# Norm-qkv and attention joined into one stage, with one landing semaphore per GLU matrix

### What does this kernel compute?

```python
xm = expmap0(layer_norm(logmap0(x)) * (1 + sc_msa) + sh_msa)
q, k, v = (_to_heads(plin(xm, w, b)) for w, b in ((w_q, b_q), (w_k, b_k), (w_v, b_v)))
qt, kt, vt = logmap0(q), logmap0(k), logmap0(v)          # 16 heads of 16
scores = einsum('bhqd,bhkd->bhqk', qt, kt) / sqrt(HD)
attn = softmax(scores)
out_h = expmap0(einsum('bhqk,bhkd->bhqd', attn, vt))
attn_out = plin(_from_heads(out_h), w_o, b_o)
...
h = silu(x @ w1 * s) * (x @ w2 * s)                      # w1, w2, h1, h2, w3 ternary
h = gelu(h @ h1 * s); h = gelu(h @ h2 * s)
out = h @ w3 * s
```

### What was edited?

The two stages become one. The q tiles are turned fifth and sixth, the rest of the k tiles between the first rounds of attention; VectorE makes the high parts of the last five pairs and copies the last four to kT. Attention's rounds go token tile by token tile, and all four head groups within a tile, with the sums of all groups kept in two PSUM banks; scores have two PSUM buffers instead of three, the weights four SBUF buffers instead of three, and ScalarE copies the sums to oT. Each GLU load has a semaphore of its own: four matrices are scanned by VectorE at the end of the joined stage, g_w3 at the start of `heads_out`, where the rest of the test is done as well.

```diff
+    ORDER = (0, 1, 2, 3, NT, NT + 1, 4, 5, 6, 7)
+    ON_ACT = 6
+    HG = 4
+    N_ALL = H // HG * NT
...
-        HIGH_DVE = (5, 7, 9)
+        HIGH_DVE = (5, 6, 7, 8, 9)
+        def weights_of(n):
+            slot = n % 4
+            at = vT[:, slot, :] if slot < 2 else x[:, 2 * slot - 4:2 * slot - 2, :].rearrange("p s n -> p (s n)")
+            return at.rearrange("p (m t) -> p m t", m=HG)
+        def scores_of(n):
+            return ps[:, 2 * (n % 2):2 * (n % 2) + 2, :].rearrange("p b n -> p (b n)").rearrange("p (m t) -> p m t", m=HG)
+        def sums_of(g):
+            return ps_v[:, g // 2, g % 2 * OWN:(g % 2 + 1) * OWN]
...
             @block.tensor
                 pe.wait_ge(S["ident"], 16)
-                for i in range(TK):
+                for i in range(ON_ACT + 1):
                     turn_pair(i)
+                def scores(n):
+                    kc, g = n // HG, n % HG
+                    if n == 0:
+                        pe.wait_ge(S["used"], ON_ACT)
+                        pe.wait_ge(S["x"], NT + OT)
+                    if kc >= G:
+                        pe.wait_ge(S["used_v"], kc - G + 1)
+                    if n >= 2:
+                        pe.wait_ge(S["e"], n - 1)
+                    for m in range(HG):
+                        h = g * HG + m
+                        rows = slice(h % 2 * 64, h % 2 * 64 + 64)
+                        last = nc.tensor.matmul(scores_of(n)[:, BANK_OF[m], :], kT[rows, h // 2, kc * P:(kc + 1) * P],
+                                                qT[rows, h // 2, :], start=True, stop=True)
+                    last.then_inc(S["s"], 1)
+                scores(0)
+                scores(1)
+                turn_pair(ON_ACT + 1)
+                for n in range(N_ALL):
+                    kc, g = n // HG, n % HG
+                    pe.wait_ge(S["e"], n + 1)
+                    if n + 2 < N_ALL:
+                        scores(n + 2)
+                    if g == 0:
+                        pe.wait_ge(S["v_pool"], kc + 1)
+                        pe.wait_ge(S["pad"], 2 if kc < G else 4)
+                    for m in range(HG):
+                        last = nc.tensor.matmul(sums_of(g)[m * PAD:(m + 1) * PAD, :], vs[:, kc, g * HG + m, :],
+                                                weights_of(n)[:, BANK_OF[m], :], start=kc == 0 and g % 2 == 0, stop=kc == NT - 1 and g % 2 == 1,
+                                                skip_group_check=True)
+                    last.then_inc(S["pv"], 1)
+                    if n == 1 or n == 4:
+                        turn_pair(ON_ACT + 2 + n // 4)
...
             @block.scalar
-                for i in range(G, TK):
-                    take_pair(i - 2)
-                    if i not in HIGH_DVE:
-                        high(i)
-                take_pair(TK - 2)
-                take_pair(TK - 1)
+                take_pair(2)
+                high(4)
+                for i in range(3, ON_ACT):
+                    take_pair(i)
+                act.wait_ge(S["own_in"], 2 * PARTS - 1)
+                for n in range(N_ALL):
+                    act.wait_ge(S["s"], n + 1)
+                    if n == 2:
+                        act.wait_ge(S["v_pool"], G)
+                    if n >= 4:
+                        act.wait_ge(S["pv"], n - 3)
+                    nc.scalar.activation(weights_of(n), scores_of(n), ACT.Exp, scale=0.25 / (QSC * QSC)).then_inc(S["e"], 1)
+                act.wait_ge(S["lo"], TK)
+                act.wait_ge(S["v_pool"], NT)
+                for b in range(2):
+                    act.wait_ge(S["pv"], N_ALL - 2 + 2 * b)
+                    nc.scalar.activation(oT[:, 2 * b:2 * b + 2, :], ps_v[:, b, :].rearrange("p (g t) -> p g t", g=2),
+                                         ACT.Copy).then_inc(S["taken"], 1)
...
             @block.vector
+                def take_pair(i):
+                    dve.wait_ge(S["t"], i + 1)
+                    V.tensor_copy(across(i), ps_t[:, i % 2, :].rearrange("p (h t) -> p h t", t=P)).then_inc(S["used_v"], 1)
                 for i in range(G, TK):
                     if i in HIGH_DVE:
                         high(i)
                     if i + 2 < TK:
                         scaled(i + 2)
                     lower(i)
+                    if i > ON_ACT:
+                        take_pair(i - 1)
+                take_pair(TK - 1)
+                for i in range(4):
+                    dve.wait_ge(glu_loaded[i], 16)
+                    V.tensor_reduce(low_bits[:, i:i + 1], matrices[i].bitcast(U16)[:, :, 0::2], AX.XY,
+                                    ALU.max).then_inc(S["bits"], 1)
+                dve.wait_ge(S["bits"], 4)
...
-def attention(nc, sems, qT, kT, vs, oT, glu_weights, glu_loaded, general):
...
 heads_out, vector:
+                dve.wait_ge(w3_landed, 16)
+                V.tensor_reduce(low_bits[:, 4:5], w3.bitcast(U16)[:, :, 0::2], AX.XY, ALU.max).then_inc(S["bits"], 1)
+                V.memset(ones[:, :], 1.0).then_inc(S["bits"], 1)
                 for i in range(OT):
                     dve.wait_ge(S["o"], i + 1)
...
+                dve.wait_ge(S["bits"], 2)
+                V.tensor_reduce(any_low[:, :], low_bits[:, :], AX.X, ALU.max).then_inc(S["bits"], 1)
+                dve.wait_ge(S["bits"], 3)
+                V.tensor_scalar(is_exact[:, :], any_low[:, :], 0.5, None, ALU.is_lt).then_inc(S["bits"], 1)
...
+                dve.wait_ge(S["counted"], 1)
+                V.tensor_scalar(general[:, :], ps_bits[0:1, 0:1], P - 0.5, None, ALU.is_lt).then_inc(S["general"], 1)
...
 tail:
-        glu_loaded = stack.enter_context(nc.semaphore("glu_loaded"))
+        glu_loaded = [stack.enter_context(nc.semaphore("landed_" + name)) for name, _, _ in specs]
```

More of the change, by code:

```diff
@@ L1706, in _, with norm_attention @@
                         last.then_inc(S["t"], 1)
-def norm_qkv(nc, sems, A, w, b_kv, ident, sel, pick, x1, v_first, ada, vT, qT, kT, vs, vTq, r, spare, w_landed, late, scratch, last_in):
+def norm_attention(nc, sems, A, w, b_kv, ident, sel, pick, x1, v_first, ada, vT, qT, kT, vs, vTq, r, x, spare, w_landed, late, scratch, last_in,
+                   matrices, glu_loaded, low_bits, oT):
     G = NT // 2
@@ L1719, in norm_qkv @@
     SB = 2
+    ORDER = (0, 1, 2, 3, NT, NT + 1, 4, 5, 6, 7)
+    ON_ACT = 6
+    HG = 4
+    N_ALL = H // HG * NT
+    BANK_OF = (0, 2, 1, 3)
     with ExitStack() as stack:
@@ L1727, in norm_qkv @@
         v = [v_first, v_second]
-        x = s.sb("x_qkv", [P, SLOTS, 2 * D])
         sq = qT[:, :, :].rearrange("p h t -> p (h t)").bitcast(F32).rearrange("p (b n) -> p b n", b=SB)
@@ L1736, in norm_qkv @@
         ps_t = s.ps("ps_t", [P, 2, 2 * BANK], F16)
-        names = "turn turned own_in own_r full x sq nh floors logs roots caps alpha k_pool k_dve v_pool hi hi_v lo t used pad bias ident pick"
+        names = "turn turned own_in own_r full x sq nh floors logs roots caps alpha k_pool k_dve v_pool hi hi_v lo t used used_v pad bias ident pick s e pv taken bits"
         S = {n: s.sem("q_" + n) for n in names.split()}
@@ L1754, in twice @@
             slot = pair[i % 2][:, :, :, :]
-            if i < NT:
+            if ORDER[i] < NT:
                 return slot.rearrange("p h (r c) d -> p h r c d", c=2)[:, :, part, :, :]
@@ L1761, in doubled, with across @@
             return ap.unsqueeze(2).broadcast_to([P, H, 2, HD])
+        def across(i):
+            n = ORDER[i]
+            return kT[:, :, n * P:(n + 1) * P] if n < NT else qT[:, :, (n - NT) * P:(n - NT + 1) * P]
         def highs(i):
@@ L1860, in turn_pair @@
                     if i >= 2:
-                        pe.wait_ge(S["used"], i - 1)
+                        pe.wait_ge(S["used"], min(i - 1, ON_ACT))
+                    if i - 2 >= ON_ACT:
+                        pe.wait_ge(S["used_v"], i - 1 - ON_ACT)
                     for h in range(0, H, 2):
@@ L1914, in high @@
                         act.wait_ge(S["t"], i - 1)
-                    nc.scalar.activation(twice(i, 0), doubled(vector(i)[0]), ACT.Copy).then_inc(S["hi"], 1)
+                    nc.scalar.activation(twice(i, 0), doubled(vector(ORDER[i])[0]), ACT.Copy).then_inc(S["hi"], 1)
                 def take_pair(i):
                     act.wait_ge(S["t"], i + 1)
-                    dst = kT[:, :, i * P:(i + 1) * P] if i < NT else qT[:, :, (i - NT) * P:(i - NT + 1) * P]
+                    dst = across(i)
                     nc.scalar.activation(dst, ps_t[:, i % 2, :].rearrange("p (h t) -> p h t", t=P), ACT.Copy).then_inc(S["used"], 1)
@@ L1956, in _ @@
                 high(3)
-                for i in range(G, TK):
-                    take_pair(i - 2)
-                    if i not in HIGH_DVE:
-                        high(i)
-                take_pair(TK - 2)
-                take_pair(TK - 1)
+                take_pair(2)
[16 more added lines that the diff above has]
+                                         ACT.Copy).then_inc(S["taken"], 1)
```

(42 more changed lines are left out.)

### What does the profiler show before the change?

How to read it: one execution, slowest core, us unless ns; L and a number is a source line. 1 busy time by engine, 2 the same in 40 slices (tenths; PEclk the granted TensorE clock), 3 DMA queues, 4 the chain that set the end, 5 groups by cost and what they waited for, 6 DMA issues and landing times. The chain is left out here.

```text
span 731.7 us, 16701 instructions; the slowest of 8 cores (724.5 to 731.7 us)
## 1 busy us (share of the span) xinstructions
PE 575.8 (79%) x5976; PEld 348.6 (48%) x5976; DVE 554.5 (76%) x1132; ACT 423.7 (58%) x1168; POOL 291.2 (40%) x304
## 2 busy tenths in 40 slices
PE   5968899999977877897667888878847844376998
PEld 2545578998873322332122443325433222264886
DVE  3976668888874878899989999998882586565633
ACT  1487777777763756655773556652577924433431
POOL 0400011111111378886888999992560000001422
PEclk9978889999998999998987999999976977596999
DMA  8320000000002000000000000000499300000000
GB/s 236 92 87 3 4 3 4 4 4 4 4 4 60 0 1 0 1 0 0 0 1 0 0 1 1 0 0 1 124 288 300 85 0 0 1 0 2 1 2 15
DMA packets 13065, 24.47 MB, mean 33 GB/s; under 512 B 3248, under 2 KB 7984, under 8 KB 12976
## 3 DMA queue, kind: packets, MB, share of 16 engines
q1 hardware_dynamic: 12976, 23.34, 11.0%
HBM read 23.07 MB, written 0.26 MB: 32 GB/s over the span
## 5 line engine op out<-in xcount | busy, mean ns | idle before, releaser
L1215 POOL TENSOR_TENSOR hc<-hh,cb 128x512 f32<-128x512 f32 x126 | 164.3, 1329 | 8.8 <-DVE hh L1384 4.0
L992 PE MATMUL ps_y<-hc,ident 128*128 128x512 f32 x256 | 140.4, 642 | 10.5 <-POOL hc L1215 8.0
L1117 ACT ACTIVATE ps_a<-dt,a_neg 128x512 f32<-128x512 f32 x128 | 88.4, 690 | 47.9 <-DVE hh L1384 45.7
L500 POOL TENSOR_TENSOR hf<-og,tc 128x62 f32<-128x62 f32 (+2 forms) x66 | 21.2, 321 | 160.6 <-ACT tc L482 113.3
L1384 DVE TENSOR_TENSOR_SCAN hh<-ps_a,bx 128x512 f32<-128x512 f32 x64 | 76.0, 1210 | 10.9 <-ACT ps_a L1117 10.3
L992 PEld LDWEIGHTS ps_y<-hc,ident 128*128 128x128 f32 x256 | 46.6, 199 | 67.8 <-POOL hc L1215 50.7
L1384 DVE TENSOR_TENSOR_SCAN hh<-ps_a,state,bx 128x512 f32<-128x512 f32 x64 | 77.9, 1270 | 0.2 <-DVE bx L1333 0.2
L1333 DVE TENSOR_TENSOR bx<-uu,ps_r 128x1536 f32<-128x1536 f32 x31 | 53.7, 1733 | 1.8 <-PE ps_r L902 1.7
L1191 POOL TENSOR_TENSOR bx<-uu,b 128x512 f32<-128x512 f32 x31 | 39.4, 1272 | 28.0 <-ACT b L1104 25.3
L398 PE MATMUL ps_o<-h,wq 128*128 128x32 f16 (+3 forms) x1216 | 48.6, 178 | 0.0
L431 PE MATMUL ps_if<-h,wq 128*128 128x64 f16 (+1 forms) x1024 | 41.3, 194 | 5.4 <-DVE h L530 1.1
(11 more groups left out here) (445 smaller groups left out, 1399.7 us busy)
## 6 DMA issues: line engine op xcount, KB each, us to landing
g_h<-in_h1T SPq DMA_DIRECT2D x1, 4096.0 KB, 29.6
g_h<-in_h2T SPq DMA_DIRECT2D x1, 4096.0 KB, 36.7
w_f<-in_w_f SPq DMA_DIRECT2D x2, 1024.0 KB, 10.0
w_ada<-in_w_ada SPq DMA_DIRECT2D x1, 1536.0 KB, 6.1
xT<-in_xT SPq DMA_DIRECT2D x2, 512.0 KB, 8.0
wx<-in_Wx SPq DMA_DIRECT2D x2, 512.0 KB, 9.3
wh<-in_Wh SPq DMA_DIRECT2D x1, 1024.0 KB, 10.4
w_in<-in_w_in SPq DMA_DIRECT2D x1, 1024.0 KB, 6.7
```

What stands on the lines that cost most here:

```text
L992: nc.tensor.matmul(ps_y[:, c, :], ident[:, :], hc[:, c, :], start=False, stop=n == DS - 1, skip_group_check=True).then_inc(S["y"], 1)
L1117: nc.scalar.activation(ps_a[:, i % 2, :], dt[:, j, c, :], ACT.Exp, scale=a_neg[:, c, n:n + 1]).then_inc(S["ab"], 1)
L1215: nc.gpsimd.tensor_tensor(hc[:, c, :], hh[:, r % 2, c, :], cb[:, r % 3, :], ALU.mult).then_inc(S["hc"], 1)
```

### What were the times without the change?

| what | us |
|---|---|
| time before, median of 3 | 734.13 (733.19 to 734.25) |
| the profiled execution's own time | 733.52 |
| its span on the slowest core | 731.7 |
| busy PE / DVE / ACT / POOL | 575.8 / 554.5 / 423.7 / 291.2 |
| Exp of attention, 32 times (line 2147) | 29.7 busy, 558.6 to 590.3 |
| scans of GLU matrices, 2 large and 3 small (line 2161) | 17.4 + 6.7 busy |
| ScalarE's copies of turned pairs to kT and qT (line 1921) | 1.02 each, 540.0 to 557.6 |
| first instruction of `attention` / of `heads_out` on TensorE | 557.9 / 601.7 |
| loads g_w1, g_w2, g_h1, g_h2: issued | 526.0, 527.0, 528.1, 530.5 |
| the same: from issue to landing | 13.8, 18.3, 29.6, 36.7 |
| load g_w3: issued, and to landing | 556.6, 18.9 |
| granted TensorE clock 537.5 to 562.8 / 562.8 to 590.4 | 0.50 / 1.00 |
| granted TensorE clock 590.4 to 600.5 / 600.5 to 613 | 0.66 / 0.73 |

### What did the forecast say?

It took VectorE's GLU scans, waiting for g_w3, to bound the stage, not attention. The stage ends 14 us earlier and the bit test gives back 0.4 us: 734.1 - 14 + 0.4 = 720.5 us, range 716 to 726.

### Faster or slower?

New time over old: 0.9766, so faster.

The changed kernel takes 717.21 us (median of 8, 715.81 to 717.59) against 734.32 us (median of 8, 732.39 to 735.66) before: 17.1 us less, ratio 0.9766 with an interval of 0.9753 to 0.9778. The profiled execution took 718.57 us; its slowest core has a span of 716.8 us, the eight cores lie between 711.4 and 716.8.

The account below looks back on a forecast made before the run.

Parts of the forecast that it names:

- the scans ended the stage, not attention: End of attention: VectorE's GLU scans wait for g_w3 and end the stage; 10 us of it are pure scanning.
- The early start: Start of attention: ScalarE takes the second q tile as sixth pair, so the first exp comes at about 553.5 instead of 558.6.
- the two chains: Joined stage: ScalarE's rounds end at 587 and VectorE's scans at 585, so the stage ends at about 587 instead of 600.9.
- the start of attention: First exps on ScalarE: first at about 553.5, about 5.5 us for four, then 28 at 0.95 us, 26.6 us.
- The low clock: TensorE entering attention: one more pair turned at the low clock, then a slow-clock start of about 5.5 us for four exps.
- Two score buffers instead of three: Attention's rounds: an exp is taken as 0.95 us instead of 0.92 because scores have two buffers instead of three.
- the test of the low bits: Inside the next stage, `heads_out`: the moved bit test gives back about 0.4 us.
- The rival: All of attention: TensorE's clock stays at 0.50, 32 rounds take 50 us, kernel about 738 us; chance of slower 0.03.

### Why was the prediction nearly right, and what it sized wrongly?

**The main cause: the scans ended the stage, not attention.** In the kernel before, VectorE scanned the five GLU matrices only when the last of them, g_w3, had landed at 575.5 us, needed 24 us for it, and had the last copy of attention's sums behind them, so the stage closed at 600.7 although the last exp ended at 590.3. The prediction began with this, and it held. It left out that the scans also held up the rounds: a copy of sums had to wait between two scans, and ScalarE stood idle for 1.53 us among the exps of that core, 3.59 us on the other slowest core. With nothing but the scans changed, one semaphore per matrix and the g_w3 scan moved into the next stage, the kernel before took 721.57 us instead of 735.23: ratio 0.9809, 14.0 of the 17.2 us that the whole change brings at ratio 0.9766. With nothing but the common wait put back, all scans behind all loads, the changed kernel took 731.62 us, ratio 0.9951. (All ratios are to the kernel before, at 735.23 us beside these runs; 17.2 and 14.0 us are worked out from the ratios.)

**The early start is a second gain, and only behind the first.** The prediction put the two chains side by side, ScalarE's rounds (one Exp for each set of scores) ending at 587 and VectorE's scans at 585, and took the later one. The runs bear this out. The changed kernel ends its rounds and copies at 588.1 and its scans at 585.6, on a core that was 2.8 us later than the one of the profile before. With all ten pairs (the high and low parts of a q or k tile, which TensorE turns for the scores) turned before the first scores it lost 7.5 us (725.35 us) while the scans were free; together with the common wait the same edit cost nothing (730.35 against 731.62 us). As a gain the early start is smaller than 7.5 us: all that the change does beyond the scans brings 17.2 - 14.0, about 3 us. The kernel with all pairs turned first is slower than the kernel before with the scans alone changed (725.35 against 721.57 us), so undoing the early start in the joined stage does not give the old order back.

**A missed size: the start of attention.** The measured 717.2 us lie 3.3 us below the predicted 720.5, and most of that is here. The prediction had the first exp at 553.5, then 5.5 us for four exps at the low clock, then 0.95 us each. On the core that it was worked out for, the first exp came at 552.0 (0.8 us of this because the core was earlier in that profile), the first four took 4.1 us, and the other 28 took 26 us, 0.93 each. VectorE, put free for its scans at 563, began them at 559.6. The low clock was carried over from the kernel before, where TensorE entered attention after idle gaps and held 0.50 to 562.8, 4.4 us after the first exp (the mean of 537.5 to 562.8 is 0.53, as its start still ran at 1.00). In the changed kernel the turns run between the first scores, TensorE has no gap, and the granted clock is 1.00 from 553.4 on, 1.4 us after the first exp (up to 3.4 on the slowest core). With the turns put before the first scores instead, it stayed at 0.50 for 7 us after the first scores of the same core, and ScalarE waited about 0.5 us before several of the first exps. The Trainium skill, page "TensorE: Matmul & The Clock Gate", section "What's actually happening", says that the clock is gated to one of two levels by how busy the array has lately been; the rows agree, with 0.50 and 1.00 and the busy stretch ahead of the rise. Two score buffers instead of three cost nothing once the clock was up, where the prediction allowed 0.03 us a round: on the slowest core 24 exps from 564.6 to 586.7 are 0.92 us each, as before.

**A missed sign: the stage behind.** The prediction charged 0.4 us for the test of the low bits, moved into `heads_out`, the next stage. The test is there, but the stage became shorter, from 14.2 to 13.5 us on the mean of the cores. Before, TensorE was idle for 10 us while VectorE scanned and began `heads_out` at 0.50; its eight matmuls of the token selection took 5.53 us, and ScalarE waited 2.6 us for them. After, it comes in at 1.00, and they take 3.60 us. With the common wait put back into the changed kernel, and TensorE idle again at the end of the stage, they took 4.1 to 5.7 us and the stage 14.6. So taking the scans off the end of a stage also kept the clock up for the next one.

**A missed effect: the slowest core.** The prediction took one core's times. But the last matrix landed at 569.5 to 576.4 on the different cores, each then added the same 24 us, and the kernel lasts as long as the slowest. From the first turned pair to `heads_out` the cores took 57.7 to 64.9 us; now 47.5 to 48.3. Between the fastest and the slowest core lay 8.9 us on the mean of seven runs before, and 4.3 on that of ten after. So the metric gains a little more than a mean core does.

**The rival did not come.** The strongest case for a slower kernel was that the clock would stay at 0.50 through all rounds. It rose 1.4 to 3.4 us after the first exp on the eight cores, against 2.6 to 4.5 us before.

**What stays open.** Behind `heads_out` each core is about 1 us shorter (from there to the end 115.1 us before and 114.2 after on the mean), though no computation there changed. And in the two kernels with all pairs turned before the first scores, TensorE stopped for 0.7 to 2.9 us in the middle of a round on three and on two of eight cores, at 573 to 576 us, in the time in which the last GLU matrix lands; nothing was run on its cause. It may be part of why undoing the early start costs 7.5 us in time, while the stage of the other cores is 6.5 us longer.

### What carries over to other kernels?

When side work and main work share a stage, read which of the two ends last, and what the side work waits for: a wait that counts several loads is a wait for the last of them, and here it was worth 13.6 us. Give each load its own semaphore, and put the check of the last one where an engine waits anyway. The Trainium skill, page "DMA: Bandwidth & Descriptors", section "Rules for kernel authors", says to issue a load early, compute, and wait on its semaphore late. In this kernel the wait was late enough, but on the wrong load for four of the five matrices: VectorE stood idle for 7.04 us ahead of its first scan, waiting for g_w3, with the other four already there. And an end set by a load's landing differs from core to core, so moving it off the path helps the slowest core more than the mean.

### What did the runs show of the hardware?

- A scan by `tensor_reduce` was no faster on two-byte elements than on four-byte ones: 8192 uint16 elements per partition took 8.69 us and 2048 took 2.28 us, 1.06 and 1.11 ns an element, and a `tensor_reduce` of 2048 float32 elements in the same kernel took 2.29 us. The scans read every second 16-bit half; adjacent ones were not tried. The Trainium skill, page "VectorE: DVE Perf Modes", section "The perf-mode tier table (the rule you actually need)", states that this operation has only the 1x mode, in two-byte and in four-byte types; the trace agrees.
- The landing of the same 1 MB load, issued at 556.6 to 558.3 us on all cores, took 12.4 to 19.6 us in the kernel before. Which core gets it last is not fixed: core 6 there, core 3 with the common wait put back, core 4 with all pairs turned first as well. Why the cores differ was not tested.
- With turns (small transposes) between the first scores, and no gap, the granted clock went from 0.50 to 1.00 at 1.4 to 3.4 us after the first exp on the eight cores; with all turns ahead of the scores, and gaps of 0.2 to 0.8 us between the last of them, at 4.4 to 6.2 us. The two were changed together, so the share of the gaps is not separated.
- A TensorE that had stood idle at the end of a stage began the next at the low clock. With the common wait put back it was idle for 5.9 to 14.2 us on the eight cores; the eight transposes behind that took 1.94 us against 1.06 in the changed kernel, and the eight 128x512 float32 matmuls behind them 4.1 to 5.7 us against 3.60.
